# A two-layer graph network on one core: the results of two attention tiles moved two weights up in VectorE's order

## What was changed

In the loop that makes the 16 pieces, the results of tiles 0 and 1 stand behind pieces 9 and 10 in VectorE's order, where they stood behind pieces 11 and 12. No other line differs.

```diff
                 if n >= NT:
                     add_loops(dve, n - NT)
-                if n in (NT + 3, NT + 4):
-                    x1_made(dve, n - NT - 3)
+                if n in (NT + 1, NT + 2):
+                    x1_made(dve, n - NT - 1)
             weights2_low(dve, 2 * NT - 1)
             for t in (2, 3):
                 x1_made(dve, t)
```

## The computation

```python
def reference(x, src, dst, ...):
    edge_index = jnp.stack([src, dst])
    h = jnp.maximum(_layernorm(x, axis=-1), 0.0)
    x = x + _L0_gnn_ref(h, ..., edge_index)     # attention layer of 8 heads, elu, attention layer of 1 head
    h = jnp.maximum(_layernorm(x, axis=-1), 0.0)
    x = x + _L1_gnn_ref(h, edge_index, L1_gnn_W, L1_gnn_b)    # scaled by the degrees of the nodes
    return x

# an attention layer:
    e = jax.nn.leaky_relu(alpha_s[src] + alpha_d[dst], NEG_SLOPE)
    m = jax.ops.segment_max(e, dst, num_segments=n)
    e = jnp.exp(e - m[dst])
    denom = jax.ops.segment_sum(e, dst, num_segments=n)
    alpha = e / (denom[dst] + EPS)
    out = jax.ops.segment_sum(h[src] * alpha[:, :, None], dst, num_segments=n)
```

## Baseline

| | before |
|---|---|
| time, median of 3 runs | 1818.76 us (1817.09 to 1819.69) |
| the profiled execution's own time | 1820.55 us |
| span of the profile | 1818.8 us |
| TensorE busy | 1769.7 us, 97% |
| VectorE busy | 1379.8 us, 76% |
| ScalarE busy | 780.1 us, 43% |
| chain that ended last, shares | TensorE 74%, VectorE 10%, DMA 7%, ScalarE 5%, issue 4% |
| mean granted TensorE clock | 0.992 |

### Profiler output for the unedited kernel

How to read it: one execution, slowest core, us unless ns; L and a number is a source line. 1 busy time by engine, 2 the same in 40 slices (tenths; PEclk the granted TensorE clock), 3 DMA queues, 4 the chain that set the end, 5 groups by cost and what they waited for, 6 DMA issues and landing times.

```text
span 1818.8 us, 24911 instructions
## 1 busy us (share of the span) xinstructions
PE 1769.7 (97%) x8754; PEld 1189.1 (65%) x8754; DVE 1379.8 (76%) x2457; ACT 780.1 (43%) x1206; POOL 2.3 (0%) x11
## 2 busy tenths in 40 slices
PE   7999989899999999999999999999999999998999
PEld 3444445747576676858575676758576676888659
DVE  8989768768787787787778787787777777678721
ACT  4677135725253434435343444435343442457120
POOL 0000000000000000000000000000000000000000
PEclk9999999999999999999999999999999999998999
DMA  7442121222241413222233413222241313401001
GB/s 263 139 141 86 48 70 59 78 82 78 73 130 39 134 42 109 69 84 81 75 94 105 133 27 125 61 91 82 72 124 41 99 44 128 142 1 38 10 26 70
DMA packets 129087, 154.24 MB, mean 85 GB/s; under 512 B 21528, under 2 KB 97864, under 8 KB 126672
## 3 DMA queue, kind: packets, MB, share of 16 engines
q1 hardware_dynamic: 126848, 146.55, 27.2%
q10 hardware_dynamic: 2128, 6.29, 0.9%
HBM read 145.91 MB, written 6.91 MB: 84 GB/s over the span
## 4 chain that ended last, share of the span: by engine, by line
PE 74%; DVE 10%; DMA 7%; ACT 5%; issue 4%; SPq 0%; DVEq 0%; ACTq 0%
PE ps L1848 24%; PE ps L1881 14%; PE ps L1868 13%; PE ps L1738 11%; DMA ab_dram<-ab 4%; PE ps L2021 3%; PE ps L2029 3%; PE ps L1965 2%; DMA w_raw<-in_L_gnn_W_dram 2%; PE ps L1793 2%; DVE w_low L894 1%; ACT h_high L1479 1%; DVE tb L845 1%; DVE work L905 1%; DVE w_low L889 1%
## 5 line engine op out<-in xcount | busy, mean ns | idle before, releaser
L1848 PE MATMUL ps<-p_high,xh 128*128 128x512 f16 x720 | 273.8, 380 | 2.3 <-DVE work L881 2.3
L1848 PE MATMUL ps<-p_low,xh 128*128 128x512 f16 x720 | 273.6, 380 | 0.0
L1848 PE MATMUL ps<-p_high,xl 128*128 128x512 f16 x720 | 273.4, 380 | 0.0
L1738 PE MATMUL ps<-dst_hot,src_hot 128*128 128x512 f16 x1024 | 224.0, 381 | 11.9 <-DVE dst_hot L711 6.0
L1868 PE MATMUL ps<-z_high,w_high 128*128 128x512 f32 x576 | 225.9, 392 | 7.9 <-DVE w_low L889 5.5
L1868 PE MATMUL ps<-z_low,w_high 128*128 128x512 f32 x576 | 224.2, 389 | 0.0
L1868 PE MATMUL ps<-z_high,w_low 128*128 128x512 f32 x576 | 224.2, 389 | 0.0
L1738 PEld LDWEIGHTS ps<-dst_hot,src_hot 128*128 128x128 f16 x1024 | 100.3, 98 | 134.6 <-DVE src_hot L709 6.9
L1450 ACT ACTIVATE z_high<-work 128x512 fp32r<-128x512 f32 x96 | 60.6, 631 | 231.7 <-DVE work L881 231.7
L1881 PE MATMUL ps<-w_high,h_high 128*128 128x512 f32 x760 | 152.1, 343 | 3.7 <-DVE w_low L894 3.7
L1881 PE MATMUL ps<-w_low,h_high 128*128 128x512 f32 x760 | 148.2, 337 | 0.0
(11 more groups left out here) (249 smaller groups left out, 2856.1 us busy)
## 6 DMA issues: line engine op xcount, KB each, us to landing
w_raw<-in_L_gnn_W_dram SPq DMA_DIRECT2D x192, 384.0 KB, 3.7
wv<-in_L_gnn_W_dram SPq DMA_DIRECT2D x48, 384.0 KB, 3.7
mask_half<-mask_dram SPq DMA_DIRECT2D x14, 1024.0 KB, 7.7
as_row<-logit_rows SPq DMA_DIRECT2D x16, 512.0 KB, 5.5
ab_rows<-ab_dram SPq DMA_DIRECT2D x15, 512.0 KB, 5.3
arow<-in_L_gnn_a_src_dram SPq DMA_DIRECT2D x8, 384.0 KB, 4.7
arow<-in_L_gnn_a_dst_dram SPq DMA_DIRECT2D x8, 384.0 KB, 6.0
xt<-in_x_dram ACTq DMA_DIRECT2D x1, 3072.0 KB, 22.1
```

Source lines behind the costliest of these rows:

```text
L1738: mm = pe.matmul(ps[:, b, :], src_hot[:, c % RING, b * P:(b + 1) * P], dst_hot[:, c % RING, :], start=(j == 0), stop=(j == CG - 1))
L1848: mm = pe.matmul(bank[(k + 1) % 2], a[:, s, kk], b[j][:, s, :], start=(s == 0 and n == 0), stop=(s == NT - 1 and n == 2))
```

## On the chip

The edit hardly moved the run time (-0.35%).

The kernel became faster: 1812.34 us median of 6 runs (1811.35 to 1814.37) against 1817.99 us for the kernel before in 6 runs beside it. The ratio is 0.9965, with a 95% interval from 0.9952 to 0.9978, which is 4.0 to 8.7 us, 6.4 us in the middle. The profiled execution took 1813.88 us (span 1812.1 us), 6.7 us less than the profiled one of before. TensorE is busy for 1764.5 us instead of 1769.7, VectorE for 1379.7 instead of 1379.8. Both profiles have 24911 instructions, so no work went away: the same products kept TensorE busy for less time because fewer of them ran at the low clock.

A forecast was written before the change was run, and what follows sets the result against it. The prediction took TensorE's waits for the results of tiles 0 and 1 as the bound, then tile 4's result as a cap at 5.2 us; it took 4.8 us of that, giving 1814.0 us, range 1811.8 to 1817.0.

The forecast's parts named there:

- VectorE doesn't wait when it makes the results sooner: VectorE behind weight 9: tile 0's last product ends near 1650.1, so the first result ends near 1652.0, the second near 1655.7.
- One idle of about 1.6 us remains, and the weights come in as before at the end: TensorE before tile 5, which starts about 5.5 us sooner; weights 10 to 12 slip 0.8 to 1.6 us, supply ends near 1670.0.
- Tiles 4 and 5 run at full clock: At 0.35 us for two products, tiles 4 and 5 end near 1672 instead of 1678, tile 6 near 1680.4.
- The result of tile 4 caps the gain at 5.2 us: Degree products wait for VectorE's unmoved result of tile 4, starting near 1683.4 instead of 1688.67: 5.2 us.
- Everything behind shifts along; of the 5.2 us I take 4.8: Work behind the degree products moves with them, since VectorE waited for the degrees; 4.8 us of gain taken.
- term for tile 7: Tile 7, behind the degree products: no change in the sum; all 8.4 us at half clock would lose 5 us more.
- The clock as the way to end slower: Low spell through tiles 4 and 5 costs 4.6 us, leaving 3.8; tile 7 at half clock gives 1820 us; slower 0.06.
- 3 us of slack: Before the cap at the degree products: 3 us that absorbs a short spell of low clock.

## Review

### Why the forecast mechanism held and its size missed

The forecast was 1814.0 us, a gain of 4.8 us, with a range from 1811.8 to 1817.0. The median of 1812.34 us lies in the range; the ratio, 0.9965 of 1817.99 us, would be 1811.6 us, just under it. The direction and the mechanism were right. The size was too small for this pair of kernels: 6.4 us by the ratio (4.0 to 8.7), and 5.1 us by a second comparison on another chip (0.9972 of the kernel before, 2.9 to 7.3 us). Both intervals hold the 4.8 us, so the times alone do not show that the gain is larger than forecast; what was missing shows in the profiles.

The main cause of the measured gain: TensorE had waited 4.38 and 1.85 us for the results of tiles 0 and 1, whose PSUM banks (the memory that holds the sums) tiles 4 and 5 reuse. With both results two weights sooner one idle of 1.66 us was left, tile 5 started 5.5 us sooner, and the degree products started 5.1 us sooner (83.11 instead of 88.22 us after a mark ahead of the change), where a later result on VectorE stopped the gain. With the result of tile 0 alone moved up, tile 5 started when it had before, and the kernel took 0.9995 of the time before: it is the later result that counts.

Point by point:

- *VectorE doesn't wait when it makes the results sooner.* Right: the first result started at 1650.60 us, right behind the add of weight 9 (from 1650.46 on), with no idle, and ended at 1652.00. The second ended at 1655.58 (1655.7 forecast).
- *One idle of about 1.6 us remains, and the weights come in as before at the end.* Right: 1.66 us, and the last low part ended at 1669.96 us (1670.0 forecast).
- *Tiles 4 and 5 run at full clock.* Right for the changed kernel in both its profiles: granted clock 1.00 from 1654 to 1672 us, and in the same stretch of the second profile. Their last piece started at 1670.11 us instead of 1678.12, 8.0 us sooner. Of that, 4.57 us are idles (4.38 + 1.85 - 1.66); the other 3.4 us are what is left, for the most part products that are no longer slow. (The "1678" that the forecast called the end of these tiles is the start of their last piece; tile 6 began at 1680.24 before and at 1672.30 after. The sum does not use it.)
- *The result of tile 4 caps the gain at 5.2 us.* Right: the degree products start at 1683.46 us (1683.4 forecast) after a new idle of 2.55 us (about 3 us forecast). With the result of tile 4 and the low parts of the counts ahead of the layer-norm statistics they started 2.7 us sooner, and the idle was gone.
- *Everything behind shifts along; of the 5.2 us I take 4.8.* This step failed, in its term for tile 7. The work from the convolution on did shift along: from its start to the last operation it was 112.66 us before and after. But the forecast put the change in the length of tile 7, which follows the degree products, at nothing, and it was not nothing. Before, it ran at the low clock for 5.9 us; after, for 2.9 us. The rows of TensorE, first before and then after (line 2021 is the start of the convolution):

```profile
1691.94 0.99 PE L1965 MATMUL ps<-h_high,p_high 128*128 128x384 f32 x2
...
1697.22 0.84 PE L1965 MATMUL ps<-h_high,p_low 128*128 128x384 f32 x2
...
1703.19 0.39 PE L2021 MATMUL ps<-chi,x_high 128*128 128x512 f16 x1
```

```profile
1686.69 0.99 PE L1965 MATMUL ps<-h_high,p_high 128*128 128x384 f32 x2
...
1689.41 0.59 PE L1965 MATMUL ps<-h_low,p_high 128*128 128x384 f32 x2
...
1696.51 0.39 PE L2021 MATMUL ps<-chi,x_high 128*128 128x512 f16 x1
```

- From the start of tile 7 to the convolution it was 11.25 us before and 9.82 after: 1.4 us more gain in that pair, which brings the 5.2 us to the 6.7 us by which the spans differ. This term does not belong to the change as such. A second profile of the changed kernel had 10.76 us for that stretch, a second one of the kernel before 8.53 us, and four profiles of kernels with other edits 9.86 to 11.29. It should have widened the range on both sides, not moved its middle: these profiles do not show that the change makes the low spell shorter on average. That this pair came out above the forecast was luck of the clock, as far as the profiles show.
- *The clock as the way to end slower.* It did not happen. With both results two weights sooner, tiles 4 and 5 ran at full clock in all three profiles, and the low spell in tile 7 came before the change and without the new idle as well. (With the forecast's own numbers, 4.6 us of low clock less 3 us of slack leave 3.6 us of gain and not 3.8.)

How the 5.1 us divide between waits and clock can be estimated from the rows. From the start of tile 5 to the degree products it was 27.46 us before, with the low clock, and 25.10 us in the run with tile 4's result moved up as well, which had the full clock there. Had the changed kernel kept the low spell of before, the degree products could have started at 55.28 + 27.46 = 82.74 us after the mark, still ahead of the 83.11 at which VectorE let them start. By this estimate the shorter waits alone give the whole 5.1 us, and the 2.4 us of clock went into the new idle; no run separated the two. Filling the idles with 30 small products left the clock low and the time at 0.9996 of the kernel before.

With both results one weight sooner instead of two the degree products started at 84.29 us after the mark, 3.9 us sooner than in the first profile of before, yet the time was 0.9992 of before (0.9980 to 1.0003). Against a profile of before from the same chip the two programs differ by 3.2 us at the degree products, but by 1.7 us at the end, since that profile had no slow product in tile 7. What the low clock costs on average stays open.

### What to carry to other kernels

When a result frees a buffer for another engine, look for the last result that the other engine needs in its first round, and put it where its operands are first ready; moving only the first one gives nothing (0.9995 here). Then follow the gain to the next fixed place in the producer's order: 8.0 us won in the two tiles became 5.2 us, because another result stood 2.55 us too late, and reordering the work ahead of it gave 2.7 us more at that point, of which 0.8 us was lost again at the next one. A forecast of a few us on TensorE needs a range for the clock on both sides: one and the same program differed by 2.7 us in a stretch of 11.

### What the runs showed of the hardware

A TensorE that the profile counts as busy can still drop to the low clock. In the kernel before, TensorE had no idle from tile 6 through the degree products (128 products with 2 columns each, 3.3 us). Yet the granted clock fell within the degree products (0.79 from 1690 to 1692 us), and tile 7's first products ran at the low level, 1.2 GHz: 0.85 us for two instead of 0.52, with a granted clock of 0.50 from 1692 to 1696. With 24 products of 128 columns in an idle the clock was 1.00 during them and fell in the 1.66 us of idle behind them.

The low spells begin and end at other places in other executions of one program. Tile 7 had slow products for 5.9 us in one profile of the kernel before and none in the other, and for 2.9 and 4.6 us in the two of the changed kernel. The Trainium skill, in "TensorE: Matmul & The Clock Gate", section "What's actually happening", says that the gate follows how busy the engine has lately been, on a schedule of its own that doesn't start with the kernel, so that the point of change moves from run to run. These profiles agree that it moves: 5.9 us against none for one program.
